# Encoder layer on eight cores: stacks of a head pair by one DMA, preloaded mixer banks, merged projections, a postponed division

## The chip, the cores and the metric

The kernel runs on all 8 cores of one Trainium2 chip. Each core does one item of the batch (333 rows of 256) and shares nothing with the others. A time is the device time of the slowest core in microseconds. Three executions before the change took 76.03, 76.34 and 77.78 us, median 76.34.

## What is computed

```python
# tok: x is (64, 256, 4) per core, L = 256 rows, MODEL = 256
ew = exp(w_bias * local_mask); ek = exp(k)
y = sigmoid(q) * (ew @ (ek * v)) / (ew @ ek)
h = layernorm(y @ out_w + out_b + flatten(x)) * ln_g + ln_b
# txt: 77 rows: embedding + position, causal conv of 3 taps, softmax selections
h = concat([h, txt])                                   # 333 rows
# attention: 16 heads of 16, causal, on layernorm(h); then a SiLU gated FFN of 768
h = h + attn(layernorm(h)) @ o.T
h = h + (silu(g(n)) * u(n)) @ down.T,   n = layernorm(h)
```

The attention's softmax subtracts each row's maximum. Scores need more than 16-bit accuracy, so queries and keys are each split into a high f16 half and a low f16 half.

## The kernel before, in words

Five engines run programs written out by hand and meet at semaphores; no planner reorders anything. An engine does its instructions in the order written, so a wait holds back all that stands behind it.

**Mixer (to about 17 us).** SP's queue loads x (xs), the position weights in two halves (wb_sb, loaded_wb and loaded_wb_rest), positions, out_w, conv weights and norm rows. TensorE makes k, v, q from xs; ScalarE their exponentials; TensorE the denominators and numerators of both row tiles (L798, functions denominators and numerators). VectorE inverts the four denominator quarters (invert, L518), GpSimd multiplies each by the sigmoid (gate, L309), VectorE multiplies by the numerators (average, L513). input_and_bias (L819 to L823) adds x and out_b into the PSUM banks MIXED by 8 matmuls of xs against an identity with the bias row, res_w; recorded as 16 instructions, since an f32 matmul is two passes. mixer_out (L825) then adds y @ out_w on top. Statistics, gain and shift follow on VectorE, inverse roots on GpSimd (inverse_root, L315). The zeroing of V (L299) stands ahead of the gates on GpSimd.

**Projections (to about 28 us).** The second norm is applied tile by tile on VectorE (att.apply), TensorE transposes (columns), ScalarE and VectorE copy to xlnT (the last tile's copy is L610), and first_projections makes queries and keys of head pairs 0 to 3 for each of the three row tiles (128, 128 and 77 columns). Warm-up matmuls (keep_warm, L775) fill TensorE while it waits. Pairs 4 to 7 are projected later (projections, units P) into banks 6 and 7.

**Stacks.** A pair's scores are one matmul of depth 64 per head: QS holds for every dimension the rows high, high, low, and a row for the maxima; KS high, low, high, and a shift row (key_rows, from a DMA of its own). For pairs 0, 1, 3 and 5 (BY_TENSOR) the stacks come from selection matmuls (stack, L913 and L915) and ScalarE copies (L422, L429). For 2, 4, 6 and 7, SP issues six DMAs each (L260). low_halves (L614) makes the low halves on VectorE from PSUM minus the high half; low_halves(1) stands behind the maxima of unit ("M", 1, 1). low_ready counts 1 and 2 for the first half of the pairs, 3 and 4 for the second.

**Attention (28 to 53 us).** UNITS lists steps in one order for all engines. M: scores by query (L929), then VectorE masks and takes row maxima (row_max, L631). split_max (L329) on GpSimd halves a pair's maxima in three steps (L337, L339, L341). X: TensorE transposes them (maxima_to_rows, L933; it uses bank 6) and VectorE adds them to QS (shift_queries, L641). T: scores by key (L954), ScalarE's exponential (L458), GpSimd's causal selection (L353). W: value projections (L867). V: weighted values (L965). Then turn_values, invert_sums, normalise and turn_back (L649 to L668) divide by the sums for each group of four heads. Around the pairs touched here the order is M(1,1), W four times, X(0), M(2,0), T(0,0), M(2,1), X(1).

Of the kernel before, what the change touches and what calls it, by code (L numbers as in the profile page):

```python
# [9 lines left out]
CORES = 8  # L10
# [3 lines left out]
S = L + T  # L14
# [70 lines left out]
def read_out(unit):  # L85

    kind, pr, f = unit
    return {"P": ("low_ready", 2 * pr + 2), "M": ("row_max", 2 * pr + f + 1),
            "T": ("exp_done", 3 * pr + 2 * f + 1)}[kind]
# [6 lines left out]
def build(nc, x_mix, tokens, pos, wkvq, wbt, maskt, outw, outb, rows2,  # L96
          emb, convw, spos, wqkv_t, wo_t, select, shift_rows, key_rows, wgu, wd, out):
# [5 lines left out]
    with ctx:  # L103
# [26 lines left out]
        res_w = sb("res_w", [P, H4, F])  # L130
# [96 lines left out]
        def _(sp):  # L227
# [6 lines left out]
            load(wb_sb[:, :, P:L], wbt[:, :, P:L], "loaded_wb_rest")  # L234
            load(pos_sb[:, :], pos, "loaded_pos")
# [9 lines left out]
            load(KS[3:P:4, 1:HPAIRS, :], key_rows, "loaded_key_rows")  # L245
# [26 lines left out]
        def _(pool):  # L272
# [46 lines left out]
            for t in range(2):  # L319
                for c in range(CH):  # L320
                    gate(t, c)
# [859 lines left out]
```

## Time and profile before

| | us |
|---|---|
| median of three executions | 76.34 |
| the profiled execution | 77.1 |
| its span on the slowest core (core 1) | 75.4 |
| TensorE busy | 64.1 (85%) |
| VectorE busy | 52.8 (70%) |
| ScalarE busy | 30.1 (40%) |
| GpSimd busy | 31.4 (42%) |

The span is from a core's first instruction to its last; the execution's time holds 1.7 us more. Busy shares are averages over stages that have different limits, so they don't say which engine a stage waits for.

### The profile page before, as it was taken

What the parts mean: (1) busy time and instruction counts of PE and PEld (TensorE: products, weight loads), DVE (VectorE), ACT (ScalarE), POOL (GpSimd) and SP (SyncE); (2) the same over time, 40 slices, a digit from 0 to 9 for tenths busy, and PEclk for the clock granted to TensorE, in tenths of its full rate; (3) what the DMA queues carried; (4) which work ended last, traced back from release to release, by engine and by line L of the source; (5) the groups of instructions that cost most, each with busy time, mean ns of one, the idle gap of its engine ahead of it and who ended that gap; (6) DMA issues with size and microseconds to landing.
All of it is one profiled execution on the core that took longest, in us unless ns stands there. A gap on an engine that the chain in (4) does not pass through costs nothing.

```text
span 75.4 us, 1624 instructions; the slowest of 8 cores (73.8 to 75.4 us)
## 1 busy us (share of the span) xinstructions
PE 64.1 (85%) x534; PEld 42.0 (56%) x534; DVE 52.8 (70%) x201; ACT 30.1 (40%) x76; POOL 31.4 (42%) x87
## 2 busy tenths in 40 slices
PE   5996999974999988998798994987999499999910
PEld 2385699952359956853253453423663286777900
DVE  4710799089872258977979999976679966955750
ACT  0432730115211442445797663678000136864300
POOL 5179724225481000330667885787203500744400
PEclk9999999999569999999999999999999999999999
DMA  0749703986598751011111100000000000000014
GB/s 2 141 110 231 242 0 86 298 322 227 88 163 175 114 117 38 11 34 34 38 42 28 34 11 0 0 9 0 4 0 0 0 9 0 0 0 0 0 43 138
DMA packets 4222, 5.26 MB, mean 70 GB/s; under 512 B 1149, under 2 KB 3158, under 8 KB 4214
## 3 DMA queue, kind: packets, MB, share of 16 engines
q1 hardware_dynamic: 3438, 3.73, 16.8%
q0 software_dynamic: 320, 1.20, 9.3%
q10 hardware_dynamic: 456, 0.23, 1.3%
q8 instruction: 4, 0.07, 0.4%
q14 instruction: 4, 0.03, 0.2%
HBM read 5.48 MB, written 0.34 MB: 77 GB/s over the span
## 4 chain that ended last, share of the span: by engine, by line
PE 45%; DVE 25%; ACT 8%; DMA 7%; issue 6%; POOL 2%; SPq 2%; DVEq 1%; ACTq 0%
DVE masked L631 12%; PE banks L1078 8%; DMA wb_sb<-in_wbt 7%; PE banks L860 5%; PE banks L798 5%; PE banks L1094 5%; PE banks L775 5%; ACT probs L458 3%; PE banks L965 3%; PE banks L822 2%; PE banks L929 2%; DVE st_f L537 2%; SPq L229 2%; ACT KS L429 1%; DVE hs L709 1%
## 5 line engine op out<-in xcount | busy, mean ns | idle before, releaser
L631 DVE CUSTOM_DVE_ANT_0 masked<-banks,causal 111x111 bf16<-111x111 f32 (+2 forms) x48 | 15.7, 382 | 1.9 <-PE banks L929 1.9
L458 ACT ACTIVATE probs<-banks 128x666 f32<-128x666 f32 (+2 forms) x24 | 11.1, 510 | 3.8 <-PE banks L954 3.8
L353 POOL TENSOR_SCALAR_AFFINE_SELECT probs<-probs 128x256 f32<-128x256 f32 (+1 forms) x24 | 8.8, 386 | 4.8 <-ACT probs L458 4.4
L775 PE MATMUL banks<-const-bfloat16-1.0 128*128 128x512 bf16 x26 | 9.8, 522 | 0.8 <-PEq L1168 0.8
L360 POOL TENSOR_TENSOR hTl<-hh,hTh 128x333 f16<-128x333 f32 x5 | 4.0, 803 | 6.4 <-ACT hTh L478 6.3
L337 POOL TENSOR_SCALAR mhl<-mx 111x6 f16<-111x6 f32 x8 | 2.1, 258 | 10.2 <-DVE mx L631 10.0
L860 PE MATMUL banks<-xlnT,wqkv_sb 128*128 128x128 f32 (+1 forms) x48 | 6.3, 281 | 0.0
L965 PE MATMUL banks<-probs,V 128*32 128x333 f32 (+2 forms) x96 | 5.8, 344 | 0.4 <-ACT probs L458 0.4
L860 PEld LDWEIGHTS banks<-xlnT,wqkv_sb 128*128 128x128 f32 x48 | 5.7, 191 | 0.7 <-ACT xlnT L411 0.5
L954 PE MATMUL banks<-QS,KS 64*128 64x333 f16 (+2 forms) x48 | 4.9, 255 | 1.3 <-DVE QS L641 0.8
L1078 PE MATMUL banks<-xfl,wgu_sb 128*128 128x333 f16 x20 | 5.8, 306 | 0.0
L1078 PE MATMUL banks<-xfh,wgu_sb 128*128 128x333 f16 x20 | 5.7, 305 | 0.0
L929 PE MATMUL banks<-KS,QS 64*111 64x111 f16 (+2 forms) x48 | 5.2, 273 | 0.5 <-ACT KS L429 0.4
L775 PEld LDWEIGHTS banks<-const-bfloat16-1.0 128*128 128x128 bf16 x26 | 3.0, 123 | 4.6 <-issue 3.7
L954 PEld LDWEIGHTS banks<-QS,KS 64*128 64x128 f16 (+1 forms) x48 | 1.9, 103 | 4.9 <-ACT probs L458 2.6
L747 DVE SCALAR_TENSOR_TENSOR ag<-tg,banks 128x333 f32<-128x333 f32 x6 | 3.0, 501 | 2.3 <-ACT tg L474 2.3
L466 ACT CAST xfh<-banks 128x256 f16<-128x256 f32 (+1 forms) x3 | 1.0, 347 | 7.7 <-PE banks L1050 7.6
L798 PEld LDWEIGHTS banks<-ew,ekv 128*128 128x128 f32 x32 | 3.6, 192 | 0.6 <-ACT ekv L374 0.6
L798 PE MATMUL banks<-ew,ekv 128*128 128x128 f32 x32 | 3.8, 278 | 0.1
L929 PEld LDWEIGHTS banks<-KS,QS 64*111 64x111 f16 x48 | 2.5, 127 | 2.4 <-ACT probs L458 0.9
L631 DVE DVE_READ_ACCUMULATOR2_ANT mx<- 111x1 f32 x48 | 3.9, 80 | 0.0
L315 POOL TENSOR_TENSOR rs_f<-ve_f,nhalf 128x1 f32<-128x1 f32 (+1 forms) x3 | 1.7, 598 | 5.1 <-DVE ve_f L547 5.1
(131 smaller groups left out, 134.4 us busy)
## 6 DMA issues: line engine op xcount, KB each, us to landing
wqkv_sb<-in_wqkv_t SPq DMA_DIRECT2D x1, 768.0 KB, 6.4
wgu_sb<-in_wgu POOLq DMA_DIRECT2D x1, 768.0 KB, 9.1
sel_sb<-in_select SPq DMA_DIRECT2D x1, 512.0 KB, 7.3
wd_sb<-in_wd POOLq DMA_DIRECT2D x1, 384.0 KB, 5.9
xs<-in_x_mix SPq DMA_DIRECT2D x2, 128.0 KB, 4.0
wb_sb<-in_wbt SPq DMA_DIRECT2D x2, 128.0 KB, 5.3
outw_sb<-in_outw SPq DMA_DIRECT2D x1, 256.0 KB, 4.8
rows_sb<-in_rows SPq DMA_DIRECT2D x1, 256.0 KB, 4.7
```

What stands on the lines that cost most here:

```text
L353: g.affine_select(out=blk, in_=blk, compare_op=ALU.is_ge, fill=0.0, base=0, pattern=[[0, 2], [1, rows]], channel_multiplier=-1).then_inc(s ...
L360: g.tensor_tensor(hTl[:, c, :], hh[:, c % 2, :], hTh[:, c, :], ALU.subtract).then_inc(s["h_lo"], 1)
L458: a.activation(probs[0:rows, pr, :, QOFF[kt]:QOFF[kt] + QW[kt]], pair[0:rows, :].rearrange("p (e w) -> p e w", e=2)[:, :, off:off + QW[kt] ...
L631: last = v.tensor_tensor_reduce(masked[0:QT, e, at:at + cols], pair[0:QT, 512 * e + off:512 * e + off + cols], causal[0:QT, 3 * QT - cols: ...
L775: mm(dst, ones[:, 0:P], ones, start=True, stop=True)
L798: last = mm(dst, ekv[:, kt, nd, P * c:P * c + P], ew[:, kt, P * t:P * t + P], start=(kt == 0), stop=(kt == 1))
L860: last = mm(dst[:, t0:t0 + cols], wqkv_sb[:, qk, kc, P * c:P * c + P], xlnT[:, kc, t0:t0 + cols], start=(kc == 0), stop=(kc == CH - 1))
L929: last = mm(dst[:, off:off + QT * (t + 1)], QS[r, pr, QT * t:QT * t + QT], KS[r, pr, 0:QT * (t + 1)], start=(n == 0), stop=True, skip_grou ...
L954: last = mm(pair[0:rows, off:off + QW[kt]], KS[r, pr, t0:t0 + rows], QS[r, pr, t0:S], start=(n == 0), stop=True, skip_group_check=True)
L965: last = mm(WV[g][32 * j:32 * j + 32, t0:S], V[0:rows, kt, 4 * g + j, :], probs[0:rows, 2 * g + j // 2, j % 2, QOFF[kt]:QOFF[kt] + QW[kt]] ...
L1078: last = mm(dst[:, 0:S], wgu_sb[:, gu, kc, P * c:P * c + P], x[:, kc, :], start=(kc == 0 and x is xfh), stop=(kc == CH - 1 and x is xfl))
L1094: return mm(DOWN[t][0:rows, 0:MODEL], x[:, k, t0:t0 + rows], wd_sb[:, k, :], start=(k == 0 and x is hTh), stop=(k == HC - 1 and x is hTl), ...
```

## The change

x enters a second time as rows (x_rows, 256 KB), the bias as 128 rows (128 KB). GpSimd adds the two (xfb), ones-matmuls open the MIXED banks, and ScalarE writes xfb over them; input_and_bias is gone. The gate of the last quarter is on VectorE. V is zeroed behind the gates. The first tile of the second norm is applied by ScalarE, from an offset nmr that GpSimd makes. First projections are done for tile 0 and then for tiles 1 and 2 as one. All of q_hi, k_hi, k_lo, q_lo lie in planes[:, half, 4, 2, S]; GpSimd repeats q_hi and k_hi there and writes the shift rows; each of pairs 2 to 7 gets both its stacks by one DMA. Low halves of pairs 4 to 7 are GpSimd's, from an SBUF copy that ScalarE makes. The last pair's maxima are split on VectorE; group 0's division and group 1's turn come after the last transposes.

```diff
-BY_TENSOR = (0, 1, 3, 5)
+BY_TENSOR = (0, 1)
-BETWEEN = {1: [("Q", 3, 0)], 2: [("Q", 5, 0)],
-           3: [("W", 2, 0)], 5: [("V", 0, 1), ("V", 0, 2)], 7: [("V", 1, 1), ("V", 1, 2)]}
-AFTER = {1: [("K", 3, 0)], 2: [("K", 5, 0)], 3: [("W", 2, 1)], 4: [("V", 0, 0)]}
+BETWEEN = {3: [("W", 2, 0)], 5: [("V", 0, 1), ("V", 0, 2)], 7: [("V", 1, 1), ("V", 1, 2)]}
+AFTER = {3: [("W", 2, 1)], 4: [("V", 0, 0)]}
...
+        planes = sb("planes", [P, CH, 4, 2, S], f16)
+        q_hi, k_hi, k_lo, q_lo = (planes[:, :, k, qk, :] for k, qk in ((0, 0), (0, 1), (1, 1), (2, 0)))
+        stacks = sb("stacks", [P, HPAIRS, 2, S], f16)
+        QS, KS = stacks[:, :, 0, :], stacks[:, :, 1, :]
...
             load(wb_sb[:, :, P:L], wbt[:, :, P:L], "loaded_wb_rest")
+            load(xf[:, :, :], x_rows, "loaded_xf")
...
-            load(KS[3:P:4, 1:HPAIRS, :], key_rows, "loaded_key_rows")
...
-                        for slot in slots:
-                            sp.dma_start(stack[slot:P:4, pr, 0:S], src[row:row + 2 * HD, c, :]) \
-                                .then_inc(s[f"stacks_{pr}"], 16)
+                sp.wait_ge(s["planes_ready"], 3 * c + 3)
+                sp.wait_ge(s["low_ready"], 2 * c + 2)
+                sp.dma_start(stacks[:, pr, :, :].rearrange("p q w -> p (q w)"),
+                             planes[row:row + 2 * HD, c, :, :, :].rearrange("p k q w -> p k (q w)")) \
+                    .then_inc(s[f"stacks_{pr}"], 16)
...
+            pool.wait_ge(s["loaded_outb"], 16)
+            pool.wait_ge(s["loaded_xf"], 16)
+            for t in range(2):
+                g.tensor_tensor(xfb[:, t, :], xf[:, t, :], outb_sb[:, :], ALU.add).then_inc(s["xfb_ready"], 1)
...
+            pool.wait_ge(s["sg_ready"], 1)
+            for t, c in ((0, 0), (0, 1), (1, 0)):
+                gate(t, c)
+
             g.memset(V[:, :, :, :], 0.0).then_inc(s["zeros_ready"], 1)
...
+            inverse_root("att", 0, 1, ve_a, rs_a)
+            pool.wait_ge(s["att_rstd"], 1)
+            g.tensor_scalar(nmr[:, :], mv_a[:, 0, 0:1], rs_a[:, 0:1], -1.0, ALU.mult, ALU.mult) \
+                .then_inc(s["att_moved"], 1)
...
+            def repeat_planes(c):
...
+                g.tensor_scalar(planes[:, c, 3, 1, :], planes[:, c, 3, 1, :], shift_sb[:, 1:2], None, ALU.add) \
+                    .then_inc(s["planes_ready"], 1)
+                pool.wait_ge(s["high_ready"], 2 * c + 1)
+                g.tensor_copy(planes[:, c, 1, 0, :], q_hi[:, c, :]).then_inc(s["planes_ready"], 1)
+                pool.wait_ge(s["high_ready"], 2 * c + 2)
+                g.tensor_copy(planes[:, c, 2, 1, :], k_hi[:, c, :]).then_inc(s["planes_ready"], 1)
+
+            repeat_planes(0)
+
+            def low_halves_1():
+
+                for qk, (hi, lo) in enumerate(((q_hi, q_lo), (k_hi, k_lo))):
+                    pool.wait_ge(s["high_ready"], qk + 3)
+                    pool.wait_ge(s["qk_copied"], qk + 1)
+                    g.tensor_tensor(lo[:, 1, :], qk_copy[:, qk, :], hi[:, 1, :], ALU.subtract).then_inc(s["low_ready"], 1)
+
             for u in UNITS:
                 kind, pr, f = u
-                if kind == "M" and f == 1:
+                if kind == "M" and f == 1 and pr < HPAIRS - 1:
                     split_max(pr)
+                if u == ("M", 1, 1):
+                    repeat_planes(1)
+                    low_halves_1()
...
+                a.copy(MIXED[t], xfb[:, t, :]).then_inc(s["input_there"], 1)
...
+            a.activation(xln[:, 0, :], resid[:, 0, :], ACT.Identity, bias=nmr[:, 0:1], scale=rs_a[:, 0:1]) \
+                .then_inc(s["first_applied"], 1)
...
+                    if pr:
+                        a.copy(qk_copy[:, qk, :], PAIRS[3][:, 512 * qk:512 * qk + S]).then_inc(s["qk_copied"], 1)
...
+            v.tensor_tensor(gd[:, 1, P:2 * P], rden[:, 1, P:2 * P], sg[:, 1, P:2 * P], ALU.mult) \
+                .then_inc(s["last_gate"], 1)
...
-            att.apply(0, 1, resid[:, 0, :], xln)
...
+            def split_last_max():
...
+                v.tensor_scalar(hi, m, -1.0 / BIG, None, ALU.mult).then_inc(s["last_hi"], 1)
+                dve.wait_ge(s["last_hi"], 1)
+                v.scalar_tensor_tensor(out=lo, in0=hi, scalar=BIG, in1=m, op0=ALU.mult, op1=ALU.add) \
+                    .then_inc(s["maxima_ready"], 3)
...
-                    if u == ("M", 1, 1):
-                        low_halves(1)
-                    if u == ("M", 6, 0):
-                        invert_sums(0)
...
-                    elif u == ("M", 6, 1):
-                        normalise(0)
                     elif u == ("M", 7, 1):
-                        turn_values(1)
+                        split_last_max()
+                        invert_sums(0)
                 elif u == ("X", HPAIRS - 1, 0):
                     shift_queries(pr)
+                    normalise(0)
+                    turn_values(1)
...
+                mm(MIXED[t], ones[:, 0:P], ones[:, 0:MODEL], start=True, stop=True).then_inc(s["mixed_cleared"], 1)
...
-            def input_and_bias(t):
-
-                for h in range(H4):
-                    mm(MIXED[t][:, F * h:F * h + F], xs[:, t, h, :], res_w[:, h, :], start=(h == 0), stop=False,
-                       skip_group_check=True)
...
-                last = project(PAIRS[0][:, 512 * qk:512 * qk + S], qk, 0, *TILES[n])
+                last = project(PAIRS[0][:, 512 * qk:512 * qk + S], qk, 0, *((0, P), (P, S - P))[n])
```

maxima_to_rows is not in the diff: it keeps, for pair 0, `pe.wait_ge(s["low_ready"], 4)` (L940).

## Rows read from the trace of the kernel before

**Rows 1.** spans and granted clock of the cores: us, clock

```profile
core 0: 73.9 us, clock 1.000
core 1: 75.4 us, clock 0.977
```

**Rows 2.** chain that ended last, by engine (page of the profile)

```profile
PE 45%; DVE 25%; ACT 8%; DMA 7%; issue 6%; POOL 2%; SPq 2%; DVEq 1%; ACTq 0%
```

**Rows 3.** timeline, 7 to 28 us: start, us, engine, line, operation, tiles, count

```profile
7.51 0.94 DVE L497 TENSOR_TENSOR wbm<-wb_sb,mask_sb 128x256 f32<-128x256 f32 x2 [3.48 <-DMA wb_sb<-in_wbt]
...
12.03 0.40 DVE L513 TENSOR_TENSOR yT<-gd,banks 128x256 f32<-128x256 f32 x1
12.12 0.46 POOL L309 TENSOR_TENSOR gd<-rden,sg 128x128 f32<-128x128 f32 x1 [0.36 <-DVE rden L518]
...
12.36 0.95 DVE L518 RECIPROCAL rden<-banks 128x128 f32<-128x128 f32 x1
12.38 1.90 PE L822 MATMUL banks<-res_w,xs 128*128 128x64 f32 x16
...
15.29 0.43 DVE L537 BATCH_NORM_STATS2 st_m<-banks 128x6 f32<-128x256 f32 x1 [1.99 <-PE banks L828]
```

**Rows 4.** windows of core 1: stretch, length, busy per engine, PEclk, DMA, GB/s

```profile
17.00:18.00 1.00, 0.43 (x3) 0.14 (x1) 0.99 (x3) 0.75 (x4) 0.61 (x1) 1.00 0.91 340
...
19.00:20.00 1.00, 1.00 (x3) 0.30 (x2) 0.87 (x4) 0.51 (x2) 0.61 (x2) 0.50 0.62 68
```

**Rows 5.** the same timeline, second norm and projections

```profile
18.78 2.74 PE L775 MATMUL banks<-const-bfloat16-1.0 128*128 128x512 bf16 x6
...
23.80 2.94 PE L860 MATMUL banks<-xlnT,wqkv_sb 128*128 128x128 f32 x24
23.96 0.32 DVE L610 COPY xlnT<-banks 128x154 f32<-128x154 f32 x1 [1.24 <-PE banks L880]
...
26.59 0.30 PE L913 MATMUL banks<-q_hi,sel_sb 128*128 128x333 f16 x1
```

**Rows 6.** timeline, 26 to 42 us, around the first transposed maxima

```profile
31.30 1.99 PE L867 MATMUL banks<-wqkv_sb,xlnT 128*128 128x256 f32 x8
...
32.58 0.25 POOL L337 TENSOR_SCALAR mhl<-mx 111x6 f16<-111x6 f32 x1 [0.93 <-DVE mx L631]
32.83 0.49 DVE L619 TENSOR_TENSOR k_lo<-banks,k_hi 128x333 f16<-128x333 f32 x1
...
33.24 0.21 POOL L341 TENSOR_TENSOR mhl<-mx,mbig 111x6 f16<-111x6 f32 x1
...
33.47 0.31 PE L942 MATMUL banks<-ident_h,mhl 111*128 111x111 f16 x3 [0.17 <-POOL mhl L341]
...
34.53 0.28 DVE L631 CUSTOM_DVE_ANT_0 masked<-banks,causal 111x111 bf16<-111x111 f32 x1 [0.38 <-PE banks L929]
```

**Rows 7.** groups by line: shapes, count, busy us, mean ns, idle before

```profile
L360 POOL TENSOR_TENSOR hTl<-hh,hTh 128x333 f16<-128x333 f32 x5 | 4.0, 803 | 6.4 <-ACT hTh L478 6.3
...
L660 DVE TENSOR_TENSOR headT<-valT,denr 128x176 f32<-128x176 f32 x4 | 1.4, 354 | 0.1
...
L653 DVE RECIPROCAL denr<-valT 128x11 f32<-128x11 f32 x4 | 0.9, 222 | 0.1
...
L296 POOL TENSOR_SCALAR_AFFINE_SELECT causal<-causal 128x333 bf16<-128x333 bf16 x1 | 0.5, 459 | 0.0
```

**Rows 8.** waits of VectorE, 34.5 to 48.7 us: total, times, longest

```profile
DVE masked L631 <- PE banks L929: 0.9, 3, 0.4
```

**Rows 9.** timeline, 42 to 56 us, the last pair's maxima

```profile
48.77 0.25 POOL L337 TENSOR_SCALAR mhl<-mx 111x6 f16<-111x6 f32 x1 [0.47 <-DVE mx L631]
...
49.70 0.32 PE L942 MATMUL banks<-ident_h,mhl 111*128 111x111 f16 x3 [0.18 <-POOL mhl L341]
...
51.23 1.41 ACT L458 ACTIVATE probs<-banks 128x666 f32<-128x666 f32 x3 [0.25 <-PE banks L954]
```

**Rows 10.** DMA issues: tiles, queue, count, KB each, us to landing

```profile
QS<-q_hi SPq DMA_DIRECT2D x8, 20.8 KB, 1.9
```

More of the change, by code:

```diff
@@ L87, in read_out, with build @@
     kind, pr, f = unit
-    return {"P": ("low_ready", 2 * pr + 2), "M": ("row_max", 2 * pr + f + 1),
+    return {"P": ("qk_copied", 2) if pr else ("low_ready", 2), "M": ("row_max", 2 * pr + f + 1),
             "T": ("exp_done", 3 * pr + 2 * f + 1)}[kind]
 FFN_ORDER = (2, 0, 1)
-def build(nc, x_mix, tokens, pos, wkvq, wbt, maskt, outw, outb, rows2,
-          emb, convw, spos, wqkv_t, wo_t, select, shift_rows, key_rows, wgu, wd, out):
+def build(nc, x_mix, x_rows, tokens, pos, wkvq, wbt, maskt, outw, outb, rows2,
+          emb, convw, spos, wqkv_t, wo_t, select, shift_rows, wgu, wd, out):
     f32, bf16, f16 = mybir.dt.float32, mybir.dt.bfloat16, mybir.dt.float16
@@ L129, in build @@
         xs = sb("xs", [P, 2, H4, P])
-        res_w = sb("res_w", [P, H4, F])
+        xf = sb("xf", [P, 2, MODEL])
+        outb_sb = sb("outb_sb", [P, MODEL])
+        xfb = sb("xfb", [P, 2, MODEL])
         wkvq_sb = sb("wkvq_sb", [P, 3 * F])
@@ L318, in _ @@
             pool.wait_ge(s["sg_ready"], 1)
-            for t in range(2):
-                for c in range(CH):
-                    gate(t, c)
+            for t, c in ((0, 0), (0, 1), (1, 0)):
+                gate(t, c)
+            g.memset(V[:, :, :, :], 0.0).then_inc(s["zeros_ready"], 1)
+            pool.wait_ge(s["zeros_ready"], 1)
+            for b in range(2):
+                g.memset(V.rearrange("p t (c b j) w -> p t c b j w", b=2, j=4)[:, :, :, b, :, HD * (1 - b)], 1.0) \
+                    .then_inc(s["zeros_ready"], 1)
             inverse_root("mix", 0, 1, ve_m, rs_m)
@@ L386, in _ @@
                 .then_inc(s["sg_ready"], 1)
+            for t in range(2):
+                act.wait_ge(s["xfb_ready"], t + 1)
+                act.wait_ge(s["mixed_cleared"], t + 1)
+                a.copy(MIXED[t], xfb[:, t, :]).then_inc(s["input_there"], 1)
             act.wait_ge(s["text_tr"], 1)
@@ L490, in _ @@
             v.memset(mhl[:, :, :, :], 0.0).then_inc(s["dve_consts"], 1)
-            v.memset(QS[:, 1:HPAIRS, :], 0.0).then_inc(s["dve_consts"], 1)
+            v.memset(planes[:, :, 3, :, :], 0.0).then_inc(s["dve_consts"], 1)
             dve.wait_ge(s["loaded_mask"], 16)
@@ L876, in columns @@
             def columns(n):
-                pe.wait_ge(s["att_applied"], n + 1)
+                if n:
+                    pe.wait_ge(s["att_applied"], n)
+                else:
+                    pe.wait_ge(s["first_applied"], 1)
                 rows = TILES[n][1]
@@ L897, in _ @@
             columns(2)
-            for n in range(1, 3):
-                for qk in range(2):
-                    first_projections(n, qk)
+            for qk in range(2):
+                first_projections(1, qk)
             def projections(c, t):
@@ L1120, in halves @@
         return w.T.reshape(-1, P, w.shape[0]).transpose(1, 0, 2)
-    select = np.zeros((4, 2, HD, 4, 4, 2, HD, 4), np.float16)
-    pairs, dims = np.arange(4)[:, None], np.arange(HD)[None, :]
+    select = np.zeros((4, 2, HD, 2, 4, 2, HD, 4), np.float16)
+    pairs, dims = np.arange(2)[:, None], np.arange(HD)[None, :]
     for which, slots in enumerate(((0, 1), (2,), (0, 2), (1,))):
```

95 lines of the change are left out of this document (43 added, 52 removed).

## The prediction

> **What bounds the kernel now.** I read the spans of the cores first, then the chain that ended last, then the timeline where the change touches it. Core 1 ends last at 75.4 us and core 0 takes 73.9 [rows 1]; core 1 had its TensorE clock at 0.50 in the 20th microsecond, after a microsecond with TensorE busy for only 0.43 of it [rows 4]. The reader should see that the drop follows thin work. The chain by engine gives TensorE 45% and VectorE 25% [rows 2], but that is an average over stages, so each part below is costed in its own stage. There are four. Up to 17 us the chain runs through TensorE's averages, the 16 input-and-bias matmuls and the first statistics [rows 3]. From 18 to 28 us it runs through warm-up matmuls and projections [rows 5]. From 34.5 to 48.7 us VectorE is nearly gapless: it waited 0.9 us in all, three times, for scores [rows 8]. After that the last pair's maxima and exponentials set the end [rows 9].
>
> All sums are made against the profiled execution: span 75.4, time 77.1, so 1.7 us lie around the span. The median of the three runs is 76.34, 0.8 below that execution. I take the difference from the span and add it to the median.
>
> **Mixer banks, and what feeds them.** The 16 instructions of L822 take 1.90 us between the numerators and the output product [rows 3] and go. Two ones-matmuls of 256 columns come, ahead of the second denominators. Six of 512 columns took 2.74 us at the lower clock [rows 5], so one of 256 takes about 0.11 at full clock and both 0.2. ScalarE's two copies lie in its free time after the sigmoid. The new floor is VectorE: its last reciprocal runs 12.36 to 13.31 [rows 3], the gate of that quarter now follows it there (about 0.3, by the 0.40 of L513 for twice the columns), which makes 13.6. The first statistics, at 15.29 now [rows 3], would come at 15.29 - 1.9 + 0.2 = 13.6. Both agree; I take -1.5 and keep -1.7 as the far end. GpSimd's third gate ends at 12.58 [rows 3], the zeroing of V then runs under the output product, and the first inverse root is needed only after the statistics and their moments, near 14.7: nothing.
>
> The bias now comes as 128 KB instead of 64, and 256 KB of input rows come on SP's queue right behind the two halves of the position weights. Those halves end the first wait, at 7.51 [rows 3]. Rows and bias are 320 KB more among the first loads. Queued behind, the rows should not delay the weights; the bias, on ScalarE's queue, can. I take +0.2, with 0 and +1.0 as ends. GpSimd waits for the rows before its first gate; VectorE uses that gate at 12.03 [rows 3], so they may land 1 to 2 us after 8 us for nothing.
>
> The first tile's normalisation moves to ScalarE behind one small GpSimd operation. The warm-up matmuls of rows 5 fill TensorE until after 21 us, and VectorE loses an operation, so nothing on this core.
>
> **Merged projections.** Today 24 passes of up to 128 columns take 2.94 us, 0.122 each, starting at 23.80; the last tile's copy ends at 23.96 + 0.32 = 24.28, under them [rows 5]. After the change tiles two and three are projected together and so wait for that copy. A pass of 205 columns costs, between 0.122 and the 0.249 of a 256-column pass (1.99 us for 8 [rows 6]), 0.20: eight make 1.6, eight more for head pair 0's second half 1.0. That ends at 26.9 where selection now starts at 26.59 [rows 5]: +0.3. Front in all: -1.5 + 0.2 + 0.3 = **-1.0**.
>
> **Planes and stacks.** Pairs 2 to 7 got six DMAs each, 20.8 KB, 1.9 us to landing [rows 10]; now one with all four planes. Pair 2 is used at 34.5, its planes are complete before 27: hidden even at twice that time. The cost is elsewhere. The low halves of the second four pairs leave VectorE, where the last took until 32.83 + 0.49 = 33.32, and go to GpSimd, behind the split of pair 1's maxima. And the transposes of pair 0's maxima still wait for low_ready 4, the condition of L940, which the diff doesn't touch. Today TensorE starts them at 33.47, right behind VectorE's subtraction and its own value products [rows 6]. After the change the order on GpSimd is: split ends 33.24 + 0.21 = 33.45 [rows 6]; three passes over 333 16-bit columns (shift rows, repeated q, repeated k), for which I take the 0.459 of the 16-bit causal mask [rows 7], 1.35 together; two subtractions with f32 and f16 in and f16 out at 0.803, the very form of L360 [rows 7], 1.6. That ends at 36.4, so the transposes start 3.0 us later. Behind them in TensorE's queue stand all scores of pair 2, which VectorE waits for, with nothing else to do. Between transposes and pair 2's maxima lie 1.06 us now (33.47 to 34.53 [rows 6]), with pair 3's selection inside; without it about 0.7. Net **+2.6**. Ends: a copy at 0.25 and a subtraction at 0.55 give 1.0 less; both kinds at 0.8 give 1.05 more.
>
> VectorE's subtraction at 32.83 took 0.49 and GpSimd's same work 0.803 [rows 6, 7], 1.6 times as long. The Trainium skill, "GPSIMD Engine Reference", section 3.1, measures GpSimd's tensor_tensor at 1.96 times VectorE's. By it the two subtractions would cost 1.95 and the time would be 0.35 us above mine; the row of this kernel decides.
>
> **The stretch bound by VectorE.** Eight selection matmuls and four copies go with pairs 3 and 5, and with them the 0.9 us of waits [rows 8]. The first division moves behind the last transposes: 0.354 + 0.222 [rows 7], of which some 0.4 is start to start. Together **-1.3** (ends -0.6 and -1.6).
>
> **The clock.** TensorE finishes the value products at 33.29 [rows 6] and then has nothing until 36.4. Thin work was followed by 0.50 [rows 4]; an empty stretch may well be, on some cores. TensorE is not the bound there, so I take **+0.4** (ends 0 and +1.5) for scores that come late in the first two pairs.
>
> **The last pair.** GpSimd's three small steps, 48.77 to the transposes at 49.70 [rows 9], become two on VectorE of about 0.15 each after the same shift: the transposes come 0.45 earlier. But ScalarE is busy with pair 6 until 50.98 (51.23 less the 0.25 it waited [rows 9]), so only **-0.25** passes. The divisions put behind it fill VectorE's wait for the third group's products.
>
> **Sum:** -1.0 + 2.6 - 1.3 + 0.4 - 0.25 = +0.45. 76.34 + 0.45 = 76.8. A measurement of this kernel tells about 2% (1.5 us) from no change; this is none.
>
> **Rivals.**
> 1. Slower: GpSimd's five passes are dearer. Place: between the split at 33.45 and the transposes. Each us goes one to one into the end, since every engine waits. At 0.8 for the copies too, 76.8 + 1.05 = 77.9; with the copies and another 0.3 for the subtractions 78.2. It decides "slower" from five passes of 4.0 us. For it: no row shows a 16-bit copy on this engine. Against it: the mask's 0.459. Chance 0.15.
> 2. Clock: at 0.50 TensorE's passes double. Pair 2 and 3 with the last value products then take TensorE longer than VectorE, and 0.4 becomes 1.5: 77.9. For it: rows 4. Against it: scores are short. Chance 0.13. The Trainium skill, "TensorE: Matmul & The Clock Gate", section "HAM oscillation — how this bites in real kernels", says that idle gaps put TensorE back to half rate; by it this rival's drop comes on every core, and rows 4 point the same way.
> 3. Faster: the GpSimd chain is short (0.25 and 0.55) and the clock stays up: 76.8 - 1.0 - 0.4 = 75.4. If the front's drop on the slower cores goes as well, another 0.9 comes off, most of the difference in rows 1: 74.5. Chance of the first 0.14, of the second 0.10.
> 4. The rows of the input land after 11 us and hold GpSimd's gates: +1.0 to +2.0, 78.3. Against it: the position weights just ahead of them in the queue are there at 7.51 [rows 3]. Chance 0.05.
>
> **Numbers.** The forecast keeps 0.43. Range 75.0 to 78.3: it takes in rivals 1 to 3 but the second half of 3 and the far end of 4. Faster by over 2% (below 74.8): 0.13, rival 3's second half and a little more. Slower by over 2% (above 77.9): 0.25, halves of rivals 1 and 2, rival 4 and the forecast's upper edge. Within: 0.62.
>
> **What would show it.** Right: the first statistics near 13.8; a wait of 2.5 to 3 us on TensorE for GpSimd's subtraction of the second low halves before the first transposes, and VectorE idle as long; no waits for scores later; transposes of the last pair some 0.6 us after its maxima. Wrong: the transposes start within 1 us of the value products, or copies on GpSimd far from 0.46, or gates later than 12.6.

## The result and the profile after

The changed kernel takes 80.17 us (median; 79.97 to 81.18), the kernel before 76.65 beside it. The ratio is 1.048, with a 95% interval of 1.040 to 1.056: slower by 3.5 us. The forecast was 76.8 and its range ended at 78.3, so the prediction was wrong. Times below are medians of all executions; a ratio or a "fast median" leaves out those in a slower state that some executions of most kernels fall into, among them the profiled ones of the changed kernel (81.18 us), e1_early_x, e3_low_dve, e7_rows_later and e11_low_gpsimd_not_waited.

The page of the changed kernel, in 40 slices of 2 us: busy tenths of each engine, and the TensorE clock granted.

```profile
span 79.5 us, 1561 instructions; the slowest of 8 cores (77.5 to 79.5 us)
...
PE   5999099768779799207699999599799599999920
...
DVE  4710689899725389004995679987977975965750
...
POOL 3095166666774003991475358566600520473400
PEclk9999999999999999996555579999999999999999
```

Two things stand out. In slices 17 and 18 TensorE and VectorE read 2 and 0 or 0 and 0 while GpSimd reads 9. Right behind, TensorE's clock reads 6, 5, 5, 5, 5, 7. In the kernel before, core 1 had one short dip, near 19 us [rows 4]; here all eight cores have a long one (mean clock 0.913 to 0.954).

The timeline of core 0 at this place (start, us, engine, line, operation, tiles, count):

```profile
31.38 0.21 POOL L347 TENSOR_TENSOR mhl<-mx,mbig 111x6 f16<-111x6 f32 x1
31.55 1.13 POOL L354 TENSOR_SCALAR planes<-planes,shift_sb 128x333 f16<-128x333 f16 x1
32.63 0.47 POOL L357 COPY planes<-planes 128x333 f16<-128x333 f16 x1
33.03 0.47 POOL L359 COPY planes<-planes 128x333 f16<-128x333 f16 x1
33.46 1.59 POOL L368 TENSOR_TENSOR planes<-qk_copy,planes 128x333 f16<-128x333 f32 x2
...
35.19 0.31 PE L992 MATMUL banks<-ident_h,mhl 111*128 111x111 f16 x3 [3.95 <-POOL planes L368]
...
35.54 0.33 DVE L686 TENSOR_TENSOR stacks<-stacks,banks 128x333 f16<-128x333 f16 x1 [4.91 <-PE banks L992]
```

The transposes (L992) waited 3.95 us for GpSimd's subtractions, and VectorE 4.91 us for the transposes. They answer to the start at 33.47 in [rows 6], which followed GpSimd's split of the maxima and VectorE's own subtraction. The clock of the same core (stretch, its length, busy PE, PEld, DVE, ACT, POOL, then the granted clock):

```profile
32.00:34.00 2.00, 0.00 (x0) 0.00 (x0) 0.00 (x0) 0.00 (x0) 2.00 (x4) 1.00 0.00 0
34.00:36.00 2.00, 0.59 (x7) 0.37 (x8) 0.36 (x2) 0.00 (x0) 1.05 (x2) 1.00 0.00 0
36.00:38.00 2.00, 1.83 (x15) 0.99 (x15) 2.00 (x13) 1.15 (x3) 0.42 (x2) 0.51 0.74 119
38.00:40.00 2.00, 1.67 (x12) 0.96 (x13) 1.91 (x12) 1.14 (x4) 1.72 (x6) 0.50 0.76 226
40.00:42.00 2.00, 2.00 (x8) 0.67 (x7) 0.92 (x8) 0.55 (x2) 1.38 (x6) 0.50 0.00 0
42.00:44.00 2.00, 1.91 (x20) 0.77 (x23) 1.39 (x7) 1.55 (x5) 0.37 (x1) 0.78 0.03 8
```

The clock falls to 0.50 behind the empty stretch and stays there to about 43 us. From 40 to 42 TensorE is busy all the time and VectorE only for 0.92 of 2 us: the engine that was not the bound has become it. VectorE's waits on core 1 from 35.9 to 56 us say the same (total, times, longest). Against the 0.9 us of scores waited for in [rows 8] there are 2.6, beside the long wait itself:

```profile
DVE stacks L686 <- PE banks L992: 5.5, 2, 4.9
DVE masked L676 <- PE banks L979: 2.6, 4, 1.1
```

**Stage by stage.** Seven instants of VectorE cut the program. Of each kernel the table has the means over eight cores of one profiled execution, in us; the time of a kernel is that of its slowest core, which can lie well above such a mean. Loads: up to the first masked weights. Mixer: from there to the first statistics. Project: to the first masked scores. Pair 0: to the adding of pair 0's transposed maxima to its queries (L686). Pairs 1-6: to the same for pair 6. Pair 7: to the same for pair 7. Rest: to the first output sum. "Sum" is the sum of the seven. The last stage is 21.47 in every kernel: whatever moves the last adding moves the end.

| kernel | loads | mixer | project | pair 0 | pairs 1-6 | pair 7 | rest | sum |
|---|---|---|---|---|---|---|---|---|
| before | 6.81 | 7.93 | 12.84 | 5.23 | 14.79 | 1.46 | 21.47 | 70.53 |
| after | 7.76 | 6.28 | 12.90 | 9.06 | 15.60 | 1.44 | 21.47 | 74.51 |
| e1_early_x | 7.13 | 6.59 | 12.69 | 4.90 | 17.46 | 1.45 | 21.47 | 71.69 |
| e2_warm | 6.98 | 6.58 | 12.78 | 8.93 | 15.85 | 1.43 | 21.47 | 74.02 |
| e3_low_dve | 7.39 | 6.39 | 12.79 | 5.41 | 15.22 | 1.46 | 21.47 | 70.13 |
| e4_early_rows | 7.38 | 6.35 | 12.81 | 7.07 | 15.62 | 1.45 | 21.47 | 72.15 |
| e5_fill | 7.41 | 6.37 | 12.79 | 5.42 | 14.19 | 1.46 | 21.47 | 69.11 |
| e6_fill_early_rows | 7.39 | 6.46 | 12.81 | 5.41 | 14.19 | 1.47 | 21.47 | 69.20 |
| e7_rows_later | 7.32 | 7.03 | 13.02 | 5.41 | 14.19 | 1.48 | 21.47 | 69.92 |
| e8_wait_alone | 7.35 | 6.37 | 12.79 | 8.93 | 14.19 | 1.44 | 21.47 | 72.54 |
| e9_fill_alone | 7.49 | 6.33 | 12.81 | 9.05 | 16.01 | 1.44 | 21.47 | 74.60 |
| e10_shift_by_constant | 7.28 | 6.41 | 12.92 | 9.06 | 15.47 | 1.46 | 21.47 | 74.07 |
| e11_low_gpsimd_not_waited | 6.75 | 6.72 | 12.90 | 4.90 | 14.39 | 1.48 | 21.47 | 68.61 |
| e12_separate_projections | 7.28 | 6.62 | 12.52 | 5.41 | 14.19 | 1.45 | 21.47 | 68.94 |

From before to after: +0.95 - 1.65 + 0.06 + 3.83 + 0.81 - 0.02 + 0 = +3.98. The medians differ by 3.5. The difference of two sums agrees with that of the medians within 0.6 us in every kernel timed, but for e2_warm: 3.5 by the table, and 5.0 by its median of 81.94. Its profiled execution was the fastest of its four, 81.01, 3.9 above the 77.1 of the kernel before.

The mean hides one thing in "project". In the kernel before, four cores took 12.38 or 12.39 there and the other four 13.19 to 13.43: these had the short clock drop near 19 us. After the change six cores took 12.70 or just under and two, with such a drop, 13.48 and 13.52. So on cores that kept their clock the stage grew by 0.32, and the +0.06 of the means comes from fewer drops in this one execution.

### The profile page after: what moved, and what is told of

Its sections match the earlier page's. It is cut to its first block, busy times and chain, and to the rows that moved or that the text cites. A ratio compares the mean times of both kernels' runs of the same rounds, so it can differ in the third digit from the quotient of the medians.

```text
span 79.5 us, 1561 instructions; the slowest of 8 cores (77.5 to 79.5 us)
## 1 busy us (share of the span) xinstructions
PE 62.9 (79%) x504; PEld 40.7 (51%) x504; DVE 52.3 (66%) x201; ACT 30.4 (38%) x77; POOL 36.9 (46%) x92
## 4 chain that ended last, share of the span: by engine, by line
PE 32%; DVE 16%; POOL 5%; ACT 4%; issue 2%; DVEq 1%; POOLq 0%
DVE masked L676 8%; PE banks L1122 7%; PE banks L1015 5%; PE banks L1004 5%; PE banks L1138 4%; ACT probs L498 3%; PE banks L979 3%; PE banks L916 3%; PE banks L992 2%; POOL planes L368 2%; DVE st_f L583 2%; POOL planes L354 1%; DVE hs L764 1%; PE banks L1103 1%; DVE ost L818 1%
## 5 line engine op out<-in xcount | busy, mean ns | idle before, releaser
L830 PE MATMUL banks<-const-bfloat16-1.0 128*128 128x512 bf16 x26 | 8.3, 458 | 0.8 <-PEq L1211 0.8
L1004 PE MATMUL banks<-stacks 64*128 64x333 f16 (+2 forms) x48 | 5.8, 295 | 1.9 <-DVE stacks L686 0.7
L979 PE MATMUL banks<-stacks 64*111 64x111 f16 (+2 forms) x48 | 6.4, 330 | 0.4 <-ACT stacks L469 0.4
L1015 PE MATMUL banks<-probs,V 128*32 128x333 f32 (+2 forms) x96 | 6.4, 370 | 0.4 <-ACT probs L498 0.4
L909 PE MATMUL banks<-xlnT,wqkv_sb 128*128 128x128 f32 (+2 forms) x40 | 5.8, 293 | 0.5 <-DVE xlnT L655 0.5
L686 DVE TENSOR_TENSOR stacks<-stacks,banks 128x333 f16<-128x333 f16 x8 | 2.6, 328 | 5.5 <-PE banks L992 5.5
L992 PE MATMUL banks<-ident_h,mhl 111*128 111x111 f16 x24 | 3.0, 243 | 3.9 <-POOL planes L368 3.9
L1004 PEld LDWEIGHTS banks<-stacks 64*128 64x128 f16 (+1 forms) x48 | 2.1, 111 | 6.5 <-ACT probs L498 3.8
L992 PEld LDWEIGHTS banks<-ident_h,mhl 111*128 111x128 f16 x24 | 1.6, 107 | 6.7 <-issue 5.6
L916 PE MATMUL banks<-wqkv_sb,xlnT 128*128 128x256 f32 (+1 forms) x12 | 4.3, 484 | 0.0
## 6 DMA issues: line engine op xcount, KB each, us to landing
stacks<-planes SPq DMA_DIRECT2D x6, 166.5 KB, 3.1
```

The costliest lines, as they stand in the source:

```text
L830: mm(dst, ones[:, 0:P], ones, start=True, stop=True)
L909: last = mm(dst[:, t0:t0 + cols], wqkv_sb[:, qk, kc, P * c:P * c + P], xlnT[:, kc, t0:t0 + cols], start=(kc == 0), stop=(kc == CH - 1))
L916: last = mm(dst[0:rows, :], xlnT[:, kc, t0:t0 + rows], wqkv_sb[:, 2, kc, :], start=(kc == 0), stop=(kc == CH - 1), skip_group_check=True)
L979: last = mm(dst[:, off:off + QT * (t + 1)], QS[r, pr, QT * t:QT * t + QT], KS[r, pr, 0:QT * (t + 1)], start=(n == 0), stop=True, skip_grou ...
L992: last = tr(MAXIMA[:, QTE * t:QTE * t + QT], mhl[0:QT, pr % 2, t, :], ident_h[0:QT, 0:QT])
L1004: last = mm(pair[0:rows, off:off + QW[kt]], KS[r, pr, t0:t0 + rows], QS[r, pr, t0:S], start=(n == 0), stop=True, skip_group_check=True)
```

## Experiments

Theory: the low halves on GpSimd, waited for by the condition `low_ready` 4, cost the wait; the clock costs the rest. Rival: the loss is in the new transfers, loads or the merged steps. All edits are to the changed kernel.

**The wait.** First the transposes wait only for what makes their bank free, ScalarE's copies.

```diff
-                    pe.wait_ge(s["low_ready"], 4)
+                    pe.wait_ge(s["qk_copied"], 2)
```

> The changed kernel, but the transposes of pair 0's maxima wait only until the second projections are copied out of their banks, no longer for the low halves of pairs 4 to 7. Theory (the wait, and the half clock after it, are the loss): pair 2's maxima start some 4 us earlier, but the stacks of pair 4 land only some 3 us after GpSimd's last low half, so about 2 us of waiting come back ahead of pair 4's maxima. Time 76.5 (75.8 to 77.5). Rival (the wait costs nothing beyond what VectorE would lose anyway): still 80.2.

Measured: 78.67, ratio 1.023 (1.015 to 1.030). Missed by 2.2 us. The wait of pair 0 went (9.06 to 4.90), but pairs 1-6 took 17.46. VectorE's waits on core 0, 30 to 56 us:

```profile
DVE masked L676 <- PE banks L979: 3.5, 4, 1.7
DVE stacks L686 <- PE banks L992: 1.9, 3, 0.8
```

TensorE on the same core, ahead of the longest of them:

```profile
36.13 0.46 PE L992 MATMUL banks<-ident_h,mhl 111*128 111x111 f16 x3 [1.16 <-POOL mhl L347]
...
36.87 1.14 PE L916 MATMUL banks<-wqkv_sb,xlnT 128*77 128x256 f32 x2
37.93 0.53 PE L979 MATMUL banks<-stacks 64*111 64x111 f16 x4
```

The longest ends at 38.64, at the first maxima of pair 4. TensorE was not idle before it: from 36.13 on it ran without a gap, at clock 0.50 until 42, and the value projection that stands ahead of those scores (L916) took 1.14 us, where the same two instructions took 0.66 at full clock on core 4 of e3_low_dve. TensorE's own wait was 1.16 us, for the split of pair 2's maxima, which GpSimd did behind its chain for the stacks. So a shorter wait for GpSimd came back at pair 2, with the clock's fall beside it. The transfers of pairs 4 to 7, issued from 34.91 on, may have held pair 4 back too; the trace doesn't show it.

The other way is to put the subtractions of the second low halves back on VectorE, behind the maxima of pair 1.

```diff
@@ UNITS loop, GpSimd
-                    low_halves_1()
@@ UNITS loop, VectorE
                     row_max(u, PAIRS[place(u)])
+                    if u == ("M", 1, 1):
+                        low_halves(1)
```

> The changed kernel with the low halves of pairs 4 to 7 back on VectorE, from PSUM, right after pair 1's maxima; ScalarE's copy for GpSimd is gone. The rest of the change stands. Theory: the transposes start right after that subtraction, some 3.5 us earlier, no clock drop, stacks of pair 4 land just in time: 75.0 (74.4 to 75.8), faster than the kernel before. Rival (the single DMA of 166 KB or the other parts of the change cost as much): 77 or more.

Measured: 76.85, ratio 0.995 (0.989 to 1.001); fast median 76.32. Nearly the whole loss is gone with two instructions moved (and the two ScalarE copies that fed them), so the transfers out of four planes, the merged projections and the mixer banks do not carry it. But 75.0 was expected, and the page shows the clock falling here too. Core 0:

```profile
32.00:33.00 1.00, 0.63 (x12) 0.41 (x11) 1.00 (x7) 0.64 (x2) 0.92 (x3) 1.00 0.00 0
33.00:34.00 1.00, 0.28 (x8) 0.20 (x4) 1.00 (x10) 0.69 (x2) 0.51 (x3) 1.00 0.11 19
34.00:35.00 1.00, 0.84 (x12) 0.41 (x10) 1.00 (x7) 0.73 (x1) 0.92 (x4) 1.00 0.86 163
35.00:36.00 1.00, 0.97 (x10) 0.48 (x6) 0.78 (x5) 0.70 (x2) 0.71 (x4) 0.74 0.92 172
36.00:37.00 1.00, 1.00 (x5) 0.33 (x2) 0.62 (x5) 0.00 (x0) 0.92 (x4) 0.50 0.89 267
```

There is no empty stretch. VectorE is busy all the time, TensorE 0.28 of the 34th microsecond, and the clock falls after it. So the wait was not the only cause. But it doesn't fall everywhere. In this execution six cores lost clock within pairs 1-6 and two, 3 and 4, did not. Core 4 had the same thin microsecond one later:

```profile
34.00:35.00 1.00, 0.28 (x7) 0.18 (x4) 1.00 (x8) 0.69 (x2) 0.51 (x3) 1.00 0.08 15
35.00:36.00 1.00, 0.85 (x12) 0.41 (x10) 1.00 (x7) 0.73 (x1) 0.92 (x4) 1.00 0.89 164
36.00:37.00 1.00, 0.97 (x11) 0.45 (x7) 0.80 (x5) 0.70 (x2) 0.70 (x4) 1.00 0.89 163
```

So one kernel in one execution shows what the clock is worth. Pairs 1-6 took 13.78 and 13.79 on the cores that kept it, 14.89 and 15.04 on two that lost it for part of the stage, and 16.03 to 16.09 on the four that lost it longest.

**Shorter wait.** The shift rows of both halves are made at the start, and the repeats stand ahead of the split of pair 1's maxima.

```diff
...
+                    for h in range(CH):
+                        g.tensor_scalar(planes[:, h, 3, 1, :], planes[:, h, 3, 1, :], shift_sb[:, 1:2], None, ALU.add) \
+                            .then_inc(s["planes_ready"], 1)
...
+                if u == ("M", 1, 1):
+                    repeat_planes(1)
                 if kind == "M" and f == 1 and pr < HPAIRS - 1:
                     split_max(pr)
```

> The changed kernel, but GpSimd adds both sets of shift rows at the start and repeats q_hi and k_hi of the second half before it splits pair 1's maxima, so only the two subtractions stand between split and transposes. Theory: the transposes come 2.0 us earlier; if the shorter idle stretch also keeps the clock up, 76.3, if not 78.2. Rival (the subtractions are the whole cost): 79.5.

Measured: 79.0, ratio 1.024 (1.013 to 1.036), against 78.2 expected if the clock falls. Pair 0 went from 9.06 to 7.07: 2.0 us, the 1.13 + 0.47 + 0.47 of the three passes less their overlaps. The clock fell as before (pairs 1-6 15.62). The remaining wait is the two subtractions.

**The clock.** Four kernels make a square: the wait filled or not, and the places of the removed selection matmuls filled or not. The matmuls that fill compute nothing that is used.

```diff
@@ in the wait (14 ones-matmuls)
+                    pe.wait_ge(s["qk_copied"], 2)
+                    keep_warm(bank[7], 14)
                     pe.wait_ge(s["low_ready"], 4)
@@ at the four places of the selection matmuls of pairs 3 and 5 (2 each, 333 columns)
+BETWEEN = {1: [("F", 2, 1)], 2: [("F", 2, 1)], 3: [("W", 2, 0)], ...
+AFTER = {1: [("F", 2, 1)], 2: [("F", 2, 1)], 3: [...
+                    for _ in range(pr):
+                        mm(bank[7][:, 0:S], ones[:, 0:P], ones[:, 0:S], start=True, stop=True)
```

> The changed kernel with 14 ones-matmuls of 512 columns (3.0 us at full clock) on TensorE inside the long wait before pair 0's transposes; all else waits as long as before. Theory (the wait brings the clock down, and from pair 2's maxima to the end that costs about 2.4 us): clock at 1.00 after the wait and the time 77.8 (77.2 to 78.5). Rival (VectorE bounds those pairs anyhow, so the clock costs at most the 0.4 of the prediction): 79.8.

Measured: 81.94 (81.01 to 82.3). Missed: even the fastest is 3.2 us above 77.8. The clock of core 0 held through the wait and fell behind it, in pair 3:

```profile
32.00:34.00 2.00, 2.00 (x11) 0.86 (x9) 0.00 (x0) 0.00 (x0) 2.00 (x4) 1.00 0.00 0
...
36.00:38.00 2.00, 1.14 (x15) 0.64 (x15) 2.00 (x14) 1.34 (x3) 0.49 (x2) 1.00 0.72 117
38.00:40.00 2.00, 1.61 (x13) 0.95 (x13) 2.00 (x14) 1.20 (x3) 1.64 (x6) 0.76 0.76 228
40.00:42.00 2.00, 2.00 (x8) 0.60 (x6) 0.91 (x8) 0.30 (x2) 1.34 (x5) 0.50 0.03 8
```

On all eight cores it fell somewhere in pairs 1-6. Together with e3_low_dve this gave the second theory: the selection matmuls that the change removed had kept the clock up. The next kernel is e3_low_dve with their places filled.

> The kernel of e3_low_dve (low halves of pairs 4 to 7 on VectorE) plus eight ones-matmuls of 333 columns on TensorE, two at each of the four places where the selection matmuls of pairs 3 and 5 stood. They compute nothing. Theory (those matmuls also kept TensorE's clock up; without them it fell to 0.50 in the pairs after pair 2): the clock stays at 1.00 from pair 2 to pair 5 and the time falls by 1.5 from e3's 76.85 to 75.3 (74.7 to 75.9), with more work on TensorE. Rival (VectorE or the stacks' DMAs set the pace there and the clock only follows): 76.8 or slightly more.

Measured: 75.65, ratio 0.984 (0.980 to 0.988); fast median 75.59. Adding eight matmuls without use made the kernel faster, by 1.2 us in the medians (76.85 to 75.65), of which 0.7 is left between the fast medians (76.32 to 75.59); the intervals of the two ratios don't meet. Pairs 1-6 went from 15.22 to 14.19 on the mean, with the clock at 1.00 in this stage on all eight cores, and where e3_low_dve had 0.28 the same core now has 0.71, at full clock:

```profile
33.00:34.00 1.00, 0.71 (x10) 0.41 (x9) 1.00 (x7) 0.73 (x2) 0.53 (x2) 1.00 0.00 0
...
36.00:37.00 1.00, 1.00 (x10) 0.49 (x10) 1.00 (x5) 0.74 (x3) 0.61 (x3) 1.00 0.96 241
```

The filling is not free: all eight cores took 14.19 or 14.20, 0.4 more than the two cores of e3_low_dve that kept their clock without it.

Both filled, the wait left as it is:

> The changed kernel with 14 ones-matmuls in the wait before pair 0's transposes and the eight ones-matmuls of e5_fill: GpSimd's chain and the wait stay, only TensorE's idle and thin stretches are filled. Theory (wait and clock are two separate losses): the transposes still start some 4 us after the value products, clock at 1.00 after them, and the time is e5's plus 3.3 us, 78.6. Rival (filling the wait alone was not enough for another reason): 81.9 as in e2.

Measured: 78.98, ratio 1.029 (1.023 to 1.035), 0.4 above the 78.6 expected and far from the rival's 81.9. The clock of core 0 is at full speed from 30 to 46 us, the wait is 4.8 us, and pairs 1-6 take 14.19, exactly as in e5_fill. In its profile this kernel has the whole wait and none of the clock's loss behind it.

> The changed kernel with the 8 extra ones-matmuls of 333 columns where the selection matmuls of pairs 3 and 5 stood, and nothing put into the wait; the wait of about 4.9 us stays. With the kernel that fills the wait alone and the one that fills both this completes the square. Theory A (either thin stretch is enough to bring the clock down): 80.0, clock 0.50 after the wait as before, since the wait leaves TensorE empty for 3.95 us. Rival B (the missing selection matmuls alone bring it down, an empty stretch does not): 79.0, as with both filled. I expect A, 79.8 to 80.3.

Measured: 81.65, ratio 1.068 (1.058 to 1.079). The mechanism of theory A holds (clock 0.73 and then 0.50 behind the empty stretch), but the time is 1.6 us above its 80.0. The mean of pairs 1-6 is only 0.41 above the changed kernel's; two cores took 17.3, against at most 16.15 there, and the slowest core sets the time. That the filling matmuls cost more at half rate is likely, but no run shows it apart. The square reads 80.2 (neither filled), 81.9 with a fastest of 81.0 (wait), 81.7 (places), 79.0 (both). Either thin stretch left open was followed by a drop on all eight cores of its profile. Filling only one of the two gained nothing in either kernel.

**GpSimd's 1.13 us.** Is it the column of numbers, one per partition, that makes this pass dear?

```diff
-                g.tensor_scalar(planes[:, c, 3, 1, :], planes[:, c, 3, 1, :], shift_sb[:, 1:2], None, ALU.add) \
+                by = 1.0 if c == 0 else shift_sb[:, 1:2]
+                g.tensor_scalar(planes[:, c, 3, 1, :], planes[:, c, 3, 1, :], by, None, ALU.add) \
```

> The changed kernel with one edit: the shift rows of the first four pairs are made on GpSimd by adding the constant 1.0 instead of a column of shifts, one number per partition, so these rows are not the right ones (the computation is changed there); those of the second four pairs stay as they are. One look at the durations. Theory A (the column of numbers makes the pass dear): the first pass takes about 0.47 us, like the f16 copies beside it, the second 1.13. Rival B (an f16 tensor_scalar costs 1.13 in any case, the copy is the cheap form): both take 1.13. The time stays at 80. I expect A with 0.6.

No. One execution, 80.8 us. Groups of GpSimd in this kernel (count, busy us, mean ns):

```profile
L355 POOL TENSOR_SCALAR planes<-planes 128x333 f16<-128x333 f16 x1 | 1.1, 1137 | 0.0
L355 POOL TENSOR_SCALAR planes<-planes,shift_sb 128x333 f16<-128x333 f16 x1 | 1.1, 1127 | 0.0
...
L358 POOL COPY planes<-planes 128x333 f16<-128x333 f16 x2 | 0.9, 463 | 2.3 <-ACT planes L459 2.3
```

Constant or column, the adding took 1.13; the copy of the same size and type took 0.46. Rival B held.

**What the rest is worth.** e5_fill with the early shift rows of e4_early_rows:

> e5_fill with GpSimd's shift rows for both halves at the start and its repeats of q_hi and k_hi ahead of the split of pair 1's maxima, so the stacks of pairs 4 to 7 start some 2 us earlier. Theory: in e3 the stack of pair 4 landed just as it was needed, so this gives 0.2 at most: 75.1. Rival (the stacks' landing still holds pair 4 back): 74.3.

Measured: 75.47, ratio 0.985 (0.979 to 0.991), no difference from e5_fill: GpSimd's passes are under other work there. Then the input rows are loaded behind the positions and the convolution weights:

```diff
-            load(xf[:, :, :], x_rows, "loaded_xf")
             load(pos_sb[:, :], pos, "loaded_pos")
-            load(outw_sb[:, :, :], outw, "loaded_outw")
             load(conv_sb[:, :, :], convw, "loaded_conv")
+            load(xf[:, :, :], x_rows, "loaded_xf")
+            load(outw_sb[:, :, :], outw, "loaded_outw")
```

> e6_fill_early_rows with the input rows (256 KB) loaded after positions and conv weights instead of right behind the position weights. Theory (the rows' transfer slowed the position weights, whose product started 0.95 us later on the mean of the cores than before the change): 0.7 less than e6, 74.4, with the masked weights starting near 6.9 us. Rival (the larger bias transfer on ScalarE's queue is what slows them, or chance of the run): same as e6.

Measured: 76.18, ratio 0.986 (0.976 to 0.996), the ratio of e6_fill_early_rows. Missed: the first masked weights come at 7.32 on the mean, hardly earlier than there (7.39), and the mixer takes 0.6 longer on the mean, more than half of it on one core (9.34). The place of the rows in the queue is not shown to be why the first weights are late.

> The version with low halves of the second four pairs on VectorE, early shift rows and the 8 extra ones-matmuls, with one more edit: the first head pairs' projections of tiles two and three are separate again, 24 passes instead of 16, as in the kernel before. If the step of the prediction is right that merging cost 0.3, this gives 75.2 against the 75.5 of the version without the edit and the selection starts 0.3 earlier after the first statistics. Rival: nothing, because VectorE or ScalarE set this stretch: 75.5.

```diff
-            for qk in range(2):
-                first_projections(1, qk)
+            for n in range(1, 3):
+                for qk in range(2):
+                    first_projections(n, qk)
```

Measured: 75.08, ratio 0.978 (0.968 to 0.988). The intervals of this and e6_fill_early_rows overlap, so the times tell nothing; the stage does. Its means are 12.52 against 12.81, but one core of e6_fill_early_rows had the clock drop near 19 us (13.52). The other seven took 12.70 to 12.72, all eight cores here 12.51 or 12.52. Merging cost 0.19, not the 0.3 of the prediction.

Last, the change as its low halves were meant: on GpSimd, but waited for by nobody before pair 4. It is e1_early_x with e4_early_rows and the filled places.

> The changed kernel with three edits together: the transposes of pair 0's maxima wait only for ScalarE's copies of the second projections, the shift rows of both halves are made at the start and the second repeats ahead of the split of pair 1's maxima, and the 8 extra ones-matmuls stand where the selection matmuls stood. The low halves stay on GpSimd. Theory A (the wait and the clock were the whole loss): VectorE is rid of two subtractions of 0.49 and nothing waits for GpSimd's before pair 4's stacks, 75.0. Rival B (the wait comes again, since VectorE runs into pair 4 before the stacks of pair 4 have landed, GpSimd's subtractions and then 3.1 us of transfer after them): 76.5 to 77.5. I expect B's mechanism, small: 76.0.

Measured: 75.28, ratio 0.981 (0.976 to 0.986): theory A, not my 76.0. Pair 0 takes 4.90, the shortest, and the wait doesn't come again (pairs 1-6 14.39). VectorE's waits on core 0 from 31 to 56 us, beside those of e1_early_x above:

```profile
DVE stacks L688 <- PE banks L994: 1.4, 2, 0.8
DVE masked L678 <- PE banks L981: 0.9, 2, 0.6
```

This kernel and e12_separate_projections are faster than both the kernel before and the changed one. The two are not told apart, nor are they from e5_fill (75.65), whose interval overlaps theirs.

## Why the prediction was wrong

Stage by stage the prediction's +0.45 was -1.0 (loads, mixer, projections), +3.0 (pair 0), -1.7 + 0.4 (pairs 1-6: 0.4 from transposes to pair 2, 1.3 VectorE's stretch, and the clock), -0.25 (pair 7). Measured: -0.64, +3.83, +0.81, -0.02. The misses are 0.4, 0.8, 2.1 and 0.2.

The steps that failed are three terms of that sum. The clock was taken at +0.4 and cost 1.8 in pairs 1-6. The stretch bound by VectorE was booked with a gain of 1.7, 0.4 of it twice, and gave 1.0. GpSimd's shift rows were priced at 0.459 and took 1.13.

**Right.** The place of the wait, what was late (GpSimd's subtraction, by the unchanged condition of L940) and who stood behind it. The subtractions: 1.6 predicted, 1.59 measured. Copies: 0.459 taken, 0.47 measured. The mixer banks: -1.5 taken, -1.65 measured. Transfers of whole stacks: hidden; 3.1 us to landing for 166.5 KB against 1.9 for 20.8 KB [rows 10].

GpSimd's subtraction took 0.795, VectorE's 0.49 [rows 6]: 1.62 times. The Trainium skill, "GPSIMD Engine Reference", section 3.1, measures 1.96 times for tensor_tensor, in an f32 addition over 2048 elements per partition. For this case's form, an f32 less an f16 over 333, the measurement decides.

**Pair 0, +0.8.** The prediction priced "three passes over 333 16-bit columns" by the one 16-bit row, the causal mask's 0.459. Two of the three are copies and took that. The third, the shift rows, adds and took 1.13: 0.67 of the 0.83. Rival 1 had a dearer pass at this very place, but for the copies. A row for a mask was taken for an addition because the width was the same.

**Pairs 1-6, +2.1: the clock.** It was taken at 0.4, with the reason that TensorE is not the bound there. At half clock it became the bound (busy for all of the time from 40 to 42, VectorE for 0.92 of 2 us). With the clock up and nothing filled the stage is 13.79 (cores 3 and 4 of e3_low_dve), in the changed kernel 15.60: 1.8, more than rival 2's 1.5. The comparison crosses two kernels that differ in who makes the low halves; e5_fill and e8_wait_alone differ in the same, and both take 14.19. The prediction saw the empty stretch as the cause, and that alone is enough (e9_fill_alone). What it did not see is that the change thins the stage itself: the step "Eight selection matmuls and four copies go" was booked only as a gain. In e3_low_dve, with no long wait near it, that step cost six of eight cores 1.1 to 2.3 us. The Trainium skill, "TensorE: Matmul & The Clock Gate", section "HAM oscillation — how this bites in real kernels", says that idle gaps put TensorE back to half rate. The trace agrees (0.00 busy from 32 to 34, then 0.51 and 0.50). e3_low_dve adds that the drop came without an empty stretch too, behind a microsecond at 0.28, and that two cores went through the same work without it.

**Pairs 1-6: VectorE's stretch.** Of the 1.7 booked, 1.0 came: 14.79 before, 13.79 on the two cores of e3_low_dve with the clock up. The waits for scores on core 4 of it, 32.5 to 47 us:

```profile
DVE masked L673 <- PE banks L978: 0.4, 1, 0.4
```

Against the 0.9 of [rows 8], 0.5 us of waits went, not all. The wait of 0.38 ahead of 34.53 [rows 6] is one of those three, and the prediction had already counted it when it put the way from the transposes to pair 2's maxima at 0.7 instead of 1.06; that is 0.4 booked twice. The 0.4 that is left stands ahead of pair 4's first maxima. The first division left the stretch as booked: the last two pairs of the stage take 0.32 less together. So the reading that TensorE's selection work held VectorE back was right, and smaller than priced. In e5_fill the filling takes 0.4 of the gain back.

**Pair 7, +0.2.** The split on VectorE ended at 53.22 + 0.19 = 53.41 on core 1, early as predicted, and the adding still came 1.43 us after pair 6's (52.70), against 1.45 before. The prediction named ScalarE's exponentials as what sets the end; but the rest is 21.47 from the last adding in every kernel, so the adding is what counts, and it was held by the order in TensorE's queue. Core 1 of the changed kernel:

```profile
52.70 0.32 DVE L686 TENSOR_TENSOR stacks<-stacks,banks 128x333 f16<-128x333 f16 x1
...
53.22 0.19 DVE L725 SCALAR_TENSOR_TENSOR mhl<-mhl,mx 111x6 f16<-111x6 f16 x1
...
53.52 0.32 PE L1004 MATMUL banks<-stacks 64*128 64x333 f16 x2 [0.17 <-ACT probs L498]
...
53.77 0.32 PE L992 MATMUL banks<-ident_h,mhl 111*128 111x111 f16 x3
...
54.13 0.33 DVE L686 TENSOR_TENSOR stacks<-stacks,banks 128x333 f16<-128x333 f16 x1 [0.61 <-PE banks L992]
```

The scores of pair 6 (L1004) stand ahead of pair 7's transposes (L992), and wait for ScalarE.

**Front, +0.4.** The loads took 0.95 where 0.2 was taken (far end 1.0). The other twelve profiles of changed kernels have 6.75 to 7.49, 7.26 on the mean, so about half of it is scatter between executions; the kernel before has one profile. Projections were booked at +0.3 and are +0.06 by the means. On cores without the early clock drop they are +0.32, 0.19 of it by merging (e12_separate_projections); what the other 0.13 is, no run isolates. That the sum came near the booking is luck.

**Attribution of the 3.5 us.** One way through the kernels gives: the wait, e8_wait_alone less e5_fill, 78.98 - 75.65 = 3.3; the clock, the changed kernel less e8_wait_alone, 80.17 - 78.98 = 1.2; everything else of the change, e5_fill against the kernel before beside it, 75.65 - 77.00 = -1.35. Together 3.2. That they add up is by construction, and the 0.3 that is missing lies between the kernel before's two medians, 76.65 and 77.00. Both filled kernels carry the 0.4 of the filling, so the clock itself costs nearer 1.6 and the rest of the change gives nearer 1.7; these two are estimates from 14.19 less 13.79. The likeliest single rivals gave 77.9 and 78.2; what came was both at once, with less gain in pairs 1-6 besides, and the range held no such case.

## What to carry to other kernels

When work moves to a slower engine, look for every wait on its result that the diff leaves in place: here `low_ready` 4 was only a stand-in for "the bank is free", and the semaphore that says that had been added already (`qk_copied`). Matmuls that are removed from a stage bound by another engine are not free to remove while they keep TensorE's clock up; look at TensorE's busy share without them before booking the gain. A filling has its own price: here it cost 0.4 and saved more only because it kept the clock up through the whole stage. Count a wait once: a total over a stretch can contain the very wait that another term has booked. Before a difference of means over cores is read, look whether one core makes it. Price a pass by a row of the same kind of operation, not only of the same width and type.

## What the hardware showed unexpectedly

Eight matmuls without use made the kernel 1.2 us faster in the medians (76.85 to 75.65), 0.7 in the fast medians. The clock fell to 0.50 in e3_low_dve with no stretch in which TensorE was empty, on six cores of eight; the other two did the same work at 1.00 and took 13.79 us for pairs 1-6 where four of the six took 16.03 or more. On GpSimd an addition over 128x333 f16 elements took 1.13 us with a constant or a column, and a copy 0.46. A DMA from SBUF to SBUF of 166.5 KB landed after 3.1 us, where one of 20.8 KB took 1.9 [rows 10].
